# Attention scores in pairs of 64-row matmuls instead of 128-row ones, in a fused layer

## The edit

Each matmul of items A and ST now contracts over 64 rows: four heads of one half r of the partitions. `BD` shrinks from eight to four head columns, since head h of the lower half shares its columns with head h of the upper half. The two halves are issued one behind the other and write to different PSUM banks. Item A keeps four matmuls of 256 columns; item ST has 24 of 128 columns in place of 12 of 256, and the eight for the maxima stay 128 rows deep. The columns of scores stand in another order, which the reduction for the maxima and item PV follow. The mask is built once, at the start. The orders of items and the banks of items are as before.

```diff
-        mask8 = sb("mask8", [P, 8, SQ], F16)
+        mask4 = sb("mask4", [P, 4, SQ], F16)
...
-        BD = split("BD", [P, 2, BT, 8, SQ])
+        BD = split("BD", [P, 2, BT, 4, SQ])
...
             return engine.tensor_tensor(BD[n][:].rearrange("p g b h q -> p (g b) h q"),
-                                        q4.unsqueeze(2).to_broadcast([P, 2 * BT, 8, SQ]),
-                                        mask8[:].unsqueeze(1).to_broadcast([P, 2 * BT, 8, SQ]), ALU.mult)
+                                        q4.unsqueeze(2).to_broadcast([P, 2 * BT, 4, SQ]),
+                                        mask4[:].unsqueeze(1).to_broadcast([P, 2 * BT, 4, SQ]), ALU.mult)
...
-                    v.tensor_reduce(nmax[:, b, :], bank("A", b).rearrange("p (j n) -> p j n", j=NQ), AX.X, ALU.max,
+                    v.tensor_reduce(nmax[:, b, :].rearrange("p (g r) -> p r g", g=2),
+                                    bank("A", b).rearrange("p (r g n) -> p r g n", r=2, g=2), AX.X, ALU.max,
                                     negate=True).then_inc(*dve_at["S1"].step("max", b))
...
-                    for j in range(NQ):
-                        q = BD[0][:, j // 2, b].rearrange("p h q -> p (h q)")[:, j % 2 * P:(j % 2 + 1) * P]
-                        last = mm(out[:, j * SK:(j + 1) * SK], q, ks[0][:, b % 2, j // 2], True, True)
+                    for g in range(2):
+                        for r in range(2):
+                            rows_, lo = slice(64 * r, 64 * (r + 1)), r * 512 + g * SK
+                            last = mm(out[:, lo:lo + SK], BD[0][rows_, g, b].rearrange("p h q -> p (h q)"),
+                                      ks[0][rows_, b % 2, g], True, True)
                     last.then_inc(*pe_at["S1"].step("A", b))
...
                     for m in range(2):
                         for g in range(2):
-                            k = [ks[n][:, b % 2, g, m * P:(m + 1) * P] for n in range(2)]
-                            q = [BD[n][:, g, b].rearrange("p h q -> p (h q)") for n in range(2)]
-                            split_product(out[:, m * 512 + g * 256:m * 512 + (g + 1) * 256],
-                                          [(k[0], k[1], q[0], q[1])], start=(g == 0), stop=False)
+                            for lo_k, lo_q in ((0, 0), (0, 1), (1, 0)):
+                                for r in range(2):
+                                    rows_, lo = slice(64 * r, 64 * (r + 1)), r * 512 + m * 256 + g * P
+                                    mm(out[:, lo:lo + P], ks[lo_k][rows_, b % 2, g, m * P:(m + 1) * P],
+                                       BD[lo_q][rows_, g, b].rearrange("p h q -> p (h q)"),
+                                       m == g == lo_k == lo_q == 0, False)
                     pe.wait_ge(*dve_at["S1"].after(t, "max", b))
                     for m in range(2):
                         for j in range(NQ):
-                            last = mm(out[:, m * 512 + j * P:m * 512 + (j + 1) * P],
-                                      nmax[:, b, j:j + 1].to_broadcast([P, P]), identb[:], False, True)
+                            lo = j % 2 * 512 + m * 256 + j // 2 * P
+                            last = mm(out[:, lo:lo + P], nmax[:, b, j:j + 1].to_broadcast([P, P]), identb[:], False, True)
...
-                        p = [[ps[n][:, b % 2, m, j * P:(j + 1) * P] for n in range(2)] for m in range(2)]
+                        p = [[ps[n][:, b % 2, j % 2, m * 256 + j // 2 * P:m * 256 + (j // 2 + 1) * P] for n in range(2)]
+                             for m in range(2)]
```

More of the change, by code:

```diff
@@ L450, in bass_perceiver_layer @@
         POOL_ZEROED = 2
-        POOL_CONSTANTS = 16
-        POOL_PREP = 22
+        POOL_CONSTANTS = 17
+        POOL_PREP = 23
         ACT_FEATURES = 4
@@ L565, in before @@
                 link(g.tensor_copy(identb[:], ident[:]))
-                link(g.memset(mask8[:], 1.0))
-                link(g.affine_select(out=mask8[:], in_=mask8[:], compare_op=ALU.is_ge, fill=0.0, base=0,
+                mask8 = BD[0][:, 0, 0:2].rearrange("p b h q -> p (b h) q")
+                link(g.memset(mask8, 1.0))
+                link(g.affine_select(out=mask8, in_=mask8, compare_op=ALU.is_ge, fill=0.0, base=0,
                                      pattern=[[-DK, 8], [0, SQ]], channel_multiplier=1))
-                link(g.affine_select(out=mask8[:], in_=mask8[:], compare_op=ALU.is_ge, fill=0.0, base=DK - 1,
+                link(g.affine_select(out=mask8, in_=mask8, compare_op=ALU.is_ge, fill=0.0, base=DK - 1,
                                      pattern=[[DK, 8], [0, SQ]], channel_multiplier=-1))
+                link(g.tensor_tensor(mask4[:], mask8[:, 0:4], mask8[:, 4:8], ALU.add))
                 link(g.memset(mask_o[:], 1.0))
```

## What the kernel has to compute

```python
def _L0_xattn_ref(Q, K, V, Wq, bq, Wk, bk, Wv, bv, Wo, bo):    # Q = layernorm(x), K = V = ctx_1024
    ...
    q = proj(Q, Wq, bq)                                         # 16 heads of 16 channels
    k = proj(K, Wk, bk)
    v = proj(V, Wv, bv)
    scores = jnp.einsum('bhqd,bhkd->bhqk', q, k) / np.sqrt(Dk)
    attn = jax.nn.softmax(scores, axis=-1)
    out = jnp.einsum('bhqk,bhkd->bhqd', attn, v)
    ...
x = x + _L0_xattn_ref(...)
x = x + _L0_attn_ref(...)
x = x + _L0_ffn_ref(...)
```

## Where the time went without the edit

| | before |
|---|---|
| time, median of 3 runs (lowest to highest) | 1949.13 us (1947.74 to 1950.22) |
| the profiled execution: its time, its span | 1951.12 us, 1949.4 us |
| PE busy | 1844.7 us (95%), 17382 matmuls |
| DVE, ACT, POOL busy | 85%, 71%, 64% |
| granted TensorE clock, mean of the span | 0.975 |
| chain that ended last, by engine | PE 87%, ACT 5%, DVE 3% |
| one turn in the middle, between two stretches of the same exponential in the chain | 912.67 to 969.00, that is 56.33 us |

### Its profile

The page is one execution under the profiler, slowest core; times in us unless marked ns, Lnnn a source line. Parts: engine busy times, 40 slices in busy tenths (PEclk is TensorE's granted clock), DMA queues, the critical chain, the costliest instruction groups (busy, mean ns, idle before and its releaser), DMA issues.

```text
span 1949.4 us, 56108 instructions
## 1 busy us (share of the span) xinstructions
PE 1844.7 (95%) x17382; PEld 1520.9 (78%) x17382; DVE 1654.1 (85%) x4066; ACT 1375.5 (71%) x4078; POOL 1252.7 (64%) x1018
## 2 busy tenths in 40 slices
PE   4688999999999999999999999999999999999975
PEld 3566888888888888888888888888888888888853
DVE  4487888999988889998988999888899998988863
ACT  2365777877777778877777877777778877777742
POOL 3464766777666666766666677666666766666622
PEclk8799999999999999999999999999999999999987
DMA  6011011101100100110001101101010110000000
GB/s 231 27 31 31 10 32 34 33 27 32 32 8 32 30 32 27 32 32 18 22 30 32 32 27 32 32 8 32 30 32 27 32 32 11 29 30 33 5 4 6
DMA packets 40599, 60.97 MB, mean 31 GB/s; under 512 B 8928, under 2 KB 18016, under 8 KB 40032
## 3 DMA queue, kind: packets, MB, share of 16 engines
q1 hardware_dynamic: 40544, 60.26, 9.7%
HBM read 55.78 MB, written 4.46 MB: 31 GB/s over the span
## 4 chain that ended last, share of the span: by engine, by line
PE 87%; ACT 5%; DVE 3%; issue 2%; SPq 1%; POOL 1%; DMA 1%; ACTq 0%; POOLq 0%; DVEq 0%
PE psum L1216 77%; PE psum L1401 6%; ACT pf L777 2%; PE psum L1425 1%; PE psum L1283 1%; SPq L479 1%; ACT arg L799 1%; DMA featT<-in_fwih 1%; DVE xn L945 1%; PE psum L1376 0%; ACT ps_hi L775 0%; PE psum L1455 0%; PE psum L1311 0%; ACT ks_hi L756 0%; ACT arg L803 0%
## 5 line engine op out<-in xcount | busy, mean ns | idle before, releaser
L642 POOL TENSOR_TENSOR ps_lo<-pf,ps_hi 128x1024 f16<-128x1024 f32 x128 | 282.6, 2207 | 99.6 <-PE psum L1216 67.5
L799 ACT ACTIVATE arg<-psum,fmx 128x64 f32<-128x64 f32 x1024 | 312.4, 385 | 4.3 <-DVE arg L1081 4.3
L663 POOL TENSOR_TENSOR arg<-arg,fsum 128x1024 f32<-128x1024 f32 x128 | 257.0, 2008 | 71.8 <-DVE fsum L1089 71.8
L799 ACT ACTIVATION_READ_ACCUMULATOR arg<-psum,fmx 128x1 f32 x1024 | 271.5, 278 | 0.0
L633 POOL TENSOR_TENSOR cs_lo<-ctx_in,cs_hi 128x512 f16<-128x512 f32 x128 | 149.9, 1172 | 92.4 <-ACT cs_hi L747 92.4
L756 ACT ACTIVATE ks_hi<-psum,bkc 128x256 f16<-128x256 f32 x256 | 114.0, 525 | 106.0 <-PE psum L1216 106.0
L818 ACT COPY featT<-psum 128x512 f32<-128x512 f32 x256 | 148.9, 640 | 16.5 <-PE psum L1401 16.5
L1013 DVE TENSOR_REDUCE nmax<-psum 128x4 bf16<-128x1024 f32 x128 | 155.4, 1214 | 5.2 <-PE psum L1216 4.3
L775 ACT ACTIVATE ps_hi<-psum 128x1024 f16<-128x1024 f32 x128 | 137.6, 1075 | 21.9 <-PE psum L1216 21.6
L1216 PE MATMUL psum<-featT 128*128 128x128 f32 x1024 | 144.0, 284 | 1.6 <-ACT featT L818 1.6
L1216 PE MATMUL psum<-cs_hi,WK_hi 128*128 128x256 f16 x512 | 141.2, 276 | 3.1 <-POOL cs_lo L633 3.1
(11 more groups left out here) (275 smaller groups left out, 6633.4 us busy)
## 6 DMA issues: line engine op xcount, KB each, us to landing
ctx_in<-in_ctx SPq DMA_DIRECT2D x128, 256.0 KB, 3.2
kv_last<-kv_last_scratch SPq DMA_DIRECT2D x128, 64.0 KB, 1.9
x_in<-in_x SPq DMA_DIRECT2D x32, 128.0 KB, 2.0
out<-y_out SPq DMA_DIRECT2D x32, 128.0 KB, 1.7
arg<-in_aWq SPq DMA_DIRECT2D x1, 1024.0 KB, 4.9
featT<-in_aWk SPq DMA_DIRECT2D x1, 1024.0 KB, 7.1
ctx_in<-in_aWv SPq DMA_DIRECT2D x1, 1024.0 KB, 7.2
arg<-in_aWo SPq DMA_DIRECT2D x1, 1024.0 KB, 9.1
```

The source lines that it names most:

```text
L642: g.tensor_tensor(ps[1][:, b % 2], pf[:, b % 2], ps[0][:, b % 2], ALU.subtract)\
L663: g.tensor_tensor(f, f, fsum[:, c, 1].rearrange("p h s -> p (h s)").unsqueeze(2) .to_broadcast([P, 16, HD]), ALU.mult).then_inc(*pool_at[" ...
L799: last = s.activation(arg[:, c, h, 1], bank("F", c)[:, h * HD:(h + 1) * HD], ACT.Exp, bias=fmx[:, c, 1, h:h + 1], scale=-1.0, accum_out=fs ...
```

## Expected

TensorE was taken to bound the kernel (119.13 of 120 us busy), VectorE next. 1949 - 102 gained + 20 for switches + 15 for waits gave about 1882 us, expected between 1848 and 1940.

## Timing with the edit

Faster: a run takes 0.95% less time than it did.

The changed kernel takes 1930.47 us (median of 4 runs, 1928.35 to 1932.39) against 1948.84 us for the kernel before: a ratio of 0.9905, 95% interval 0.9888 to 0.9922, so 18.4 us faster. The forecast was 1882.

What follows compares the result with a forecast made beforehand.

Steps and rivals of the forecast that it cites:

- Both terms of the sum that were to take something back: Added to the time after the 102 us gain: 20 us for array switches and 15 us for new waits.
- The two halves overlap: In ST and A, both array halves work at once, halving streamed columns: ST 0.66 us, A 0.22 us.
- The forecast had allowed 0.73, and 102 us in all: ST's 24 matmuls limited to about 0.73 us by issue and weight loads; 0.80 us gained per sample, 128 samples.
- Switches at 40 ns, 20 us in all, a guess: Between matmuls 64 and 128 rows deep, the array partly empties: 512 switches in A and ST, 40 ns each.
- strongest way to a slower kernel: Each of 512 switches fully empties the array and exposes a weight load: 132 us, ending near 1979; chance of slower 0.11.
- New waits of 10 to 20 us: TensorE waits for VectorE's maxima and low parts, in an item order fitted to old durations: 10 to 20 us.
- VectorE was to lose 0.8 us of work a turn: VectorE saves half of a 1.53 us product each turn, about 0.8 of some 50 us.
- 94% busy: VectorE's expected load after the change, with turns 3.2 us shorter: about 94%.

## Afterwards

### Why the prediction was wrong

The direction was right, and so was the mechanism; the size was not: 67 us of gain were forecast and 18 came. Both terms of the sum that were to take something back were too small.

**The two halves overlap: right.** The pairs run at the same time, one pair of 128 columns every 0.055 us, so a pair costs what a single matmul cost, and the 24 matmuls of an ST item (the transposed scores) take about 0.67 us where 12 took 1.31. The forecast had allowed 0.73, and 102 us in all. The Trainium skill says of small contractions ("TensorE: Matmul & The Clock Gate", Part 3) that matmuls in different row groups run concurrently; the trace agrees. The columns streamed fall by 0.66 us in each ST and 0.22 us in each A (the scores for the maxima), 112 us in all.

**Switches at 40 ns, 20 us in all, a guess: the first term that failed.** The trace shows about 0.1 us at each border between 128 and 64 rows: the first full matmul starts 0.15 us after the last pair, not 0.055, and a paired A starts 0.21 us after a matmul whose like follow at 0.11. With VectorE, ScalarE and GpSimd given less to do around the scores, in both kernels, so that TensorE was busy 120.00 of 120 us, the pairs were worth 1.55 us a turn (55.54 to 53.99), while the columns saved are worth 4 x (0.66 + 0.22) = 3.5 us. Of the missing 1.95 us a turn, 62 us over the kernel, the starts of the matmuls place 1.74 us, 56 us over the kernel, at the 16 borders: 0.096 us at each, and another 0.10 at the two where float32 matmuls stand behind A. The rest lies for the most part inside the bursts. For item A the borders eat the whole gain: the stretch from its neighbour ahead to its neighbour behind took 0.53 us in pairs and 0.54 us without. The Trainium skill ("TensorEngine Tiling (Array Packing)", Key Properties) states that changing the tiling mode drains TensorE; the trace agrees that it costs, 0.1 us at a border. The forecast's strongest way to a slower kernel had a full emptying and a weight load there, 0.26 us; the border is less than half of that.

**New waits of 10 to 20 us: the second term that failed.** It was right that VectorE and the fixed order would hold TensorE, and the size was too small. In each turn TensorE waits 0.78 us for the maxima of the third sample and 0.25 us more before the fourth PV (the product with the values), where GpSimd's low part and an instruction of VectorE's end together. With the three engines relieved the changed kernel fell to 1863.7 us and the kernel before, with the same cuts, to 1919.0. A turn gained 1.90 us in the one and 0.79 in the other, so 1.11 us a turn, some 36 us of the 32 turns, are waits that the change itself brought; by the starts of the matmuls in the four kernels, 0.83 us stands ahead of the matmuls for the maxima and 0.28 us ahead of the fourth PV. Two steps of the forecast failed here. VectorE was to lose 0.8 us of work a turn by the shorter product; that became 0.53 us shorter, other instructions longer, and its work fell by 0.12 us a turn (50.57 to 50.45). (The forecast's 94% busy is 93% by its own figures; measured were 90%.) And VectorE was not alone: with the maxima over a quarter of the keys, in the changed kernel, the wait for them went, 0.6 us for ScalarE's copies came, and the kernel took 1927.5 us, no gain that can be told apart. The forecast had not counted ScalarE. It is busy 71% of the span before, but 25.27 of 25.94 us in the part of the turn where the scores lie, and 25.21 of 25.30 us there after the change.

**The sum.** In a turn, 3.5 us of columns, less 1.95 on TensorE, less 1.11 in new waits, is 0.44 us, which is what the turn lost (56.33 to 55.89): 14 us in 32 turns, and the other 4 of the 18.4 us lie at the kernel's two ends. The two losses are differences of the same turns, so that the sum closes is no check of them; the starts, which place 1.74 and 1.11 us where they arise, are one. The main cause of the small gain is thus twofold and shown. With the waits out of the way the pairs gain 55 us, not 102, mainly because of the switches. In the kernel as it stands two thirds of those 55 us go into waits for the elementwise engines, of which ScalarE and VectorE had little free time in that part of the turn even before the change. How VectorE, ScalarE and GpSimd share in them, other than by which wait TensorE sees last, no run shows.

### What to carry to other kernels

Halving the rows of a matmul so that two run at once halves its cost, but each change of depth costs some 0.1 us here, and 0.2 where float32 matmuls came next: a burst has to be long against that, and 24 small matmuls were, while four were not. Where the bounding engine has a second one close behind, look at the busy time of the others in the very stretch that gets shorter, not in the span: before the change ScalarE stood at 71% of the span and at 97% of the stretch, after it at over 99%. And where a wait goes away and the time stays, look for the next wait of the same turn before giving the first one up: here relieving one engine was worth 3 us, which the noise covers, relieving three some 67, of which the kernel before shared 32.

### What was not expected of the hardware

An instruction of VectorE on SBUF alone (128x1024 in float32, 0.68 us) took 2.58 us when GpSimd's subtraction of 128x1024 had begun 0.11 us ahead of it, and ended 0.55 us after GpSimd did; when VectorE began 0.09 us ahead, it kept its 0.68 us and GpSimd's took 2.57 us in place of 2.14. The Trainium skill ("SBUF — State Buffer", Terms) has VectorE and GpSimd share a pair of ports that one holds for a whole instruction; these rows agree. So making ScalarE faster, by leaving its table loads out, made the kernel 34 us slower: in every turn one such instruction came behind GpSimd's, and TensorE waited 1.1 us for it.
